# A two-layer attention and expert kernel: the low parts of half of the query weights and of all output weights move from VectorE to GpSimd

## What was changed

Six of the ten weight pieces (`wq` 2 and 3, `wo` 0 to 3) get their low part from GpSimd (`split_later`) and not from VectorE. They count on semaphores of their own, `later_hi` and `later_lo`; GpSimd makes them in order, after its constants and ahead of its per-group work, each after ScalarE's high part of the same piece. TensorE and the DMA queue wait on `later_lo` where they waited on `w_lo`. The last six waits on ScalarE's high parts and the six subtractions of 128 x 1024 leave VectorE's program.

```diff
--- before.py
+++ after.py
@@ -259,8 +259,24 @@
         wq_loaded = [sem(f"wq_loaded{g}") for g in range(KV)]
         wo_loaded = [sem(f"wo_loaded{g}") for g in range(KV)]
 
-        AT_WK, AT_WQ, AT_WV, AT_WO = 1, (2, 4, 5, 6), 3, (7, 8, 9, 10)
+        AT_WK, AT_WQ, AT_WV = 1, (2, 4), 3
         w_hi, w_lo = sem("w_hi"), sem("w_lo")
+        later_hi, later_lo = sem("later_hi"), sem("later_lo")
+        LATER_Q = 2
+
+        def wq_ready(eng, g):
+
+            if g < LATER_Q:
+                eng.wait_ge(w_lo, AT_WQ[g])
+            else:
+                eng.wait_ge(later_lo, g - LATER_Q + 1)
+
+        def wo_ready(eng, g):
+            eng.wait_ge(later_lo, KV - LATER_Q + g + 1)
+
+        def columns(g):
+            return slice(g * REP * HD, (g + 1) * REP * HD)
+
         ident_ready, masks_ready, filled = sem("ident_ready"), sem("masks_ready"), sem("filled")
         carry_zero = sem("carry_zero")
         half_ready = sem("half_ready")
@@ -322,12 +338,12 @@
                 load_x(1)
 
                 for g in range(KV):
-                    sp_.wait_ge(w_lo, AT_WQ[g])
+                    wq_ready(sp_, g)
                     sp_.dma_start(raw_wo[g], wo_rows[:, g * REP:(g + 1) * REP, :]).then_inc(wo_loaded[g], 16)
                 load_x(2)
                 load_res(0)
 
-                sp_.wait_ge(w_lo, AT_WO[-1])
+                wo_ready(sp_, KV - 1)
                 for out, src in ffn_loads:
                     sp_.dma_start(out, src).then_inc(ffn_loaded, 16)
                 with sp_.Fori(1, NG - 2) as i:
@@ -403,6 +419,18 @@
                     pool.memset(pad.bitcast(F32), 0.0).then_inc(consts_ready, 1)
                     pool.wait_ge(consts_ready, 3 + k)
 
+                def split_later(n, out, raw_, hi):
+
+                    pool.wait_ge(later_hi, n)
+                    pool.tensor_tensor(out, raw_, hi.bitcast(F32), ALU.subtract).then_inc(later_lo, 1)
+                    pool.wait_ge(later_lo, n)
+
+                for g in range(LATER_Q, KV):
+                    split_later(g - LATER_Q + 1, wq_sb[:, LO, :, columns(g)], raw_wq[g], wq_sb[:, HI, :, columns(g)])
+                for g in range(KV):
+                    heads = slice(g * REP, (g + 1) * REP)
+                    split_later(KV - LATER_Q + g + 1, wo_sb[:, LO, heads, :], raw_wo[g], wo_sb[:, HI, heads, :])
+
                 def rstd_of(i):
 
                     pool.wait_ge(var_ready, i + 1)
@@ -428,7 +456,7 @@
                     if g == 0:
                         pe.wait_ge(xt_lo, i + 1)
                     if isinstance(i, int) and i == 0:
-                        pe.wait_ge(w_lo, AT_WQ[g])
+                        wq_ready(pe, g)
                     for b in range(2):
 
                         need(pe, q_copied, 2 * s + b - 1)
@@ -512,7 +540,7 @@
                     if g == 0:
                         need(pe, y_read, i)
                     if isinstance(i, int) and i == 0:
-                        pe.wait_ge(w_lo, AT_WO[g])
+                        wo_ready(pe, g)
                     for t in range(TT):
                         for h in range(REP):
                             last = product(pe, yp[:, t * D:(t + 1) * D],
@@ -567,6 +595,7 @@
                 project_q(0, 1)
                 group(0, True, False)
                 pe.wait_ge(gate_loaded, 16)
+                wo_ready(pe, KV - 1)
                 with pe.Fori(1, NG - 1) as i:
                     group(i, False, False)
                 group(NG - 1, False, True)
@@ -588,8 +617,8 @@
 
             @block.scalar
             def _(act):
-                def split_hi(out, raw):
-                    act.activation(out, raw, ACT.Copy).then_inc(w_hi, 1)
+                def split_hi(out, raw, done=w_hi):
+                    act.activation(out, raw, ACT.Copy).then_inc(done, 1)
 
                 def split_experts(weights):
                     for out, src in weights:
@@ -695,11 +724,11 @@
                             split_experts(experts.split_low[g])
                         if first:
                             act.wait_ge(wo_loaded[g], 16)
-                            split_hi(wo_sb[:, HI, g * REP:(g + 1) * REP, :], raw_wo[g])
+                            split_hi(wo_sb[:, HI, g * REP:(g + 1) * REP, :], raw_wo[g], later_hi)
 
                 def split_q(g):
                     act.wait_ge(wq_loaded[g], 16)
-                    split_hi(wq_sb[:, HI, :, g * REP * HD:(g + 1) * REP * HD], raw_wq[g])
+                    split_hi(wq_sb[:, HI, :, columns(g)], raw_wq[g], w_hi if g < LATER_Q else later_hi)
 
                 xt_hi_of(0)
                 act.wait_ge(wk_loaded, 16)
@@ -851,8 +880,6 @@
                             split_experts(experts.split_up)
                         if not (last and g == 3):
                             maxes(*nxt)
-                        if first and g == 0:
-                            split_q(3)
                         if g == 2 and not last:
                             carry_k(i + 1)
                         if g == 1 and not first:
@@ -886,9 +913,6 @@
                             if g == 0:
                                 dve.wait_ge(e_lo, splits_seen[0])
                                 dve.memset(experts.down_a[HLAST:P, LO, HC - 1, :].bitcast(F32), 0.0).then_inc(keep.pad_zero, 1)
-                        if first:
-                            heads = slice(g * REP, (g + 1) * REP)
-                            split_lo(wo_sb[:, LO, heads, :], raw_wo[g], wo_sb[:, HI, heads, :], AT_WO[g])
 
                 step, splits_seen = [0], [0]
 
@@ -903,8 +927,7 @@
                     lo_part(out, raw, hi).then_inc(w_lo, 1)
 
                 def split_q(g):
-                    cols = slice(g * REP * HD, (g + 1) * REP * HD)
-                    split_lo(wq_sb[:, LO, :, cols], raw_wq[g], wq_sb[:, HI, :, cols], AT_WQ[g])
+                    split_lo(wq_sb[:, LO, :, columns(g)], raw_wq[g], wq_sb[:, HI, :, columns(g)], AT_WQ[g])
 
                 xt_lo_of(0)
                 split_lo(wk_sb[:, LO, :, :], raw_wk, wk_sb[:, HI, :, :], AT_WK)
@@ -917,7 +940,6 @@
                 v_lo_of(0)
                 normalise(0, 0, (1,))
                 v_copies(0)
-                split_q(2)
                 group(0, True, False)
                 with dve.Fori(1, NG - 2) as i:
                     group(i, False, False)
```

## The program it belongs to

```python
q = (x @ Wq).reshape(B, nb, WIN, HK, nrep, HD)
k = (x @ Wk).reshape(B, nb, WIN, HK, HD)
v = (x @ Wv).reshape(B, nb, WIN, HK, HD)
...
scores = jnp.einsum('bnqhrd,bnkhd->bnhrqk', q, kcat) * scale
scores = jnp.where(allowed[None, :, None, None], scores, NEG)
attn = jax.nn.softmax(scores, axis=-1)
out = jnp.einsum('bnhrqk,bnkhd->bnqhrd', attn, vcat)
out = out.reshape(B, T, H * HD)
return out @ Wo
...
x = _layernorm(x + _L0_attn_ref(x, Wq, Wk, Wv, Wo))
x = _layernorm(x + _L0_ffn_ref(x, ...))
```

## Baseline

| | |
|---|---|
| time, median of 3 runs | 1210.1 us (1209.6 to 1210.33) |
| the profiled execution, its own time | 1212.84 us |
| its span in the trace | 1211.0 us |
| TensorE matmul busy | 1176.1 us (97% of the span) |
| VectorE busy | 862.9 us (71%) |
| ScalarE busy | 634.3 us (52%) |
| GpSimd busy | 86.9 us (7%) |

### One profiled run, no edit

How to read it: one execution, slowest core, us unless ns; L and a number is a source line. 1 busy time by engine, 2 the same in 40 slices (tenths; PEclk the granted TensorE clock), 3 DMA queues, 4 the chain that set the end, 5 groups by cost and what they waited for, 6 DMA issues and landing times. The chain is left out here.

```text
span 1211.0 us, 24330 instructions
## 1 busy us (share of the span) xinstructions
PE 1176.1 (97%) x8389; PEld 1094.6 (90%) x8389; DVE 862.9 (71%) x2590; ACT 634.3 (52%) x1809; POOL 86.9 (7%) x111
## 2 busy tenths in 40 slices
PE   6999999999999999999999999799999999999996
PEld 6999999999999999999999998588888888888884
DVE  5776676676766766766766886767777787777776
ACT  5765665665655656656656665433333343343321
POOL 3000000000000000000000000211111211011000
PEclk9999999999999999999999999799999999999998
DMA  4131101101001001001001001100101011010001
GB/s 166 44 125 36 35 0 35 35 0 35 26 8 35 26 9 35 26 9 35 26 9 35 18 10 44 53 18 19 35 18 35 19 35 52 17 35 18 18 18 35
DMA packets 35258, 38.89 MB, mean 32 GB/s; under 512 B 2064, under 2 KB 30864, under 8 KB 35216
## 3 DMA queue, kind: packets, MB, share of 16 engines
q1 hardware_dynamic: 35216, 38.35, 9.7%
HBM read 25.76 MB, written 12.58 MB: 32 GB/s over the span
## 5 line engine op out<-in xcount | busy, mean ns | idle before, releaser
L617 ACT ACTIVATE attn_prob<-attn_neg_s,attn_neg_max 128x128 f32<-128x128 f32 x512 | 198.8, 390 | 117.8 <-DVE attn_neg_max L762 117.8
L96 PE MATMUL bank<-x1t_in,split_area 128*128 128x256 f32 x1920 | 247.3, 284 | 9.2 <-DVE split_area L738 7.7
L96 PEld LDWEIGHTS bank<-x1t_in,split_area 128*128 128x128 f32 x1920 | 234.3, 190 | 9.8 <-issue 9.6
L96 PE MATMUL bank<-attn_wo_sb,attn_o_sb 128*128 128x256 f32 x1536 | 192.1, 281 | 0.0
L96 PEld LDWEIGHTS bank<-attn_wo_sb,attn_o_sb 128*128 128x128 f32 x1536 | 183.8, 189 | 0.1
L738 DVE TENSOR_TENSOR turned<-bank,turned 128x512 fp32r<-128x512 f32 x128 | 82.4, 686 | 100.8 <-ACT turned L603 100.7
L1340 ACT ACTIVATE ffn_parts<-raw 128x512 fp32r<-128x512 f32 (+1 forms) x96 | 60.7, 632 | 169.8 <-DVE raw L1434 116.2
L603 ACT ACTIVATE turned<-bank 128x512 fp32r<-128x512 f32 x128 | 69.8, 594 | 131.1 <-PE bank L494 130.8
L483 PE MATMUL bank<-attn_kt,attn_q_sb 128*128 128x128 f32 x1024 | 126.3, 277 | 0.7 <-ACT attn_q_sb L625 0.7
L483 PEld LDWEIGHTS bank<-attn_kt,attn_q_sb 128*128 128x128 f32 x1024 | 120.6, 193 | 1.1 <-ACT attn_q_sb L625 0.9
L1330 ACT ACTIVATE raw<-bank 128x512 f32<-128x512 f32 (+1 forms) x96 | 57.1, 595 | 92.5 <-PE bank L96 92.5
(11 more groups left out here) (158 smaller groups left out, 1799.8 us busy)
## 6 DMA issues: line engine op xcount, KB each, us to landing
attn_xt_raw<-x_t SPq DMA_DIRECT2D x16, 256.0 KB, 2.7
attn_x_res<-x SPq DMA_DIRECT2D x16, 256.0 KB, 2.9
x_dram<-x_cur SPq DMA_DIRECT2D x16, 256.0 KB, 3.0
x1t_dram<-x1t_cur SPq DMA_DIRECT2D x16, 256.0 KB, 2.1
x1t_in<-x1t_dram SPq DMA_DIRECT2D x8, 512.0 KB, 3.8
ffn_x_res<-x_dram SPq DMA_DIRECT2D x8, 512.0 KB, 3.9
out<-ffn_summed SPq DMA_DIRECT2D x7, 512.0 KB, 3.2
raw<-wq SPq DMA_DIRECT2D x4, 512.0 KB, 8.5
```

The source lines that it names most:

```text
L96: last = eng.matmul(out, stationary(a, c), moving(b, c), start=start and m == 0, stop=stop and m == n - 1, skip_group_check=True)
L617: last = act.activation(out, src, ACT.Exp, bias=neg_max[:, n:n + 1], scale=-1.0, accum_out=row_sum[:, n:n + 1])
```

## Forecast, written ahead of the run

TensorE was taken to bound the kernel, full from 45 us on, so only earlier changes count: 1210.1 - 0.7 = 1209.4 us. With a possible clock gain and tenths from wo, it predicted 1209.2 us, between 1207.4 and 1211.0 us.

## Measured

Slower: a run takes 0.65% more time than it did.

The changed kernel takes 1217.65 us (median; 1217.33 to 1221.01) against 1210.1 us before: 1.0065 times as long, 95% interval 1.0052 to 1.0078. It is slower by about 7.5 us, where 1209.2 us was forecast.

A forecast was written before the change was run, and what follows sets the result against it.

The forecast's parts named there:

- The sum: Whole kernel: 1210.1 us less 0.7 us for the earlier chain gives 1209.4 us; the final prediction is 1209.2 us.
- Step 1: Before TensorE's first head outputs: without VectorE's wq 2 subtraction the chain starts 0.7 us earlier, wait 2.5 to about 1.8 us.
- Step 2: GpSimd much slower on 1024 columns, or slowing VectorE while both read the same memory: about 1212.6 us; slower given 0.05.
- Step 3: GpSimd's weight pieces after wq 2: they have several us of slack before TensorE wants them.
- Step 4: GpSimd's subtractions: 3.1 us per 1024 columns, estimated from 1.57 us for 512; wq 2 ready at 28.0 us, wanted at 28.70.
- Step 5: After TensorE's first wait: a shorter wait may spare about 3.4 us at clock 0.50, winning up to 1.7 us; chance a third.

## Afterwards

### Why the prediction of 1209.2 us was wrong: GpSimd holds VectorE, and TensorE waits in the wrong place

**The main cause, measured.** The changed kernel takes 1217.65 us against 1210.1 us before. The loss has two parts, both ahead of the end of group 0's norm. (1) GpSimd's subtractions of wq 2 and 3 run just when VectorE has to copy v within SBUF, and hold two of these copies for 2.86 and 2.79 us where they took 0.7; TensorE's wait for the head outputs grows from 2.5 to 5.2 us. (2) A new wait of TensorE for the last piece of wo stands ahead of the second group, and costs 2.1 us, some 7 us before the piece is used. With GpSimd merely started after the copies the kernel took 1210.51 us (six of ten executions below 1210.6 us, four above 1215.5 us), with that and the wait moved to its use 1209.79 us, 0.9997 times the kernel before (0.9984 to 1.0009), all six subtractions still on GpSimd. With the wq pieces alone given back to VectorE it took 1214.07 us: up to the end of group 0's norm, which comes 7.55 us late, about half of the loss belongs to wq (3.9 us), the rest to wo (3.6 us).

**The step that failed.** The sum took off 0.7 us for VectorE's lighter program and put at nothing what GpSimd's work would do to the two engines beside it: to VectorE's copies, and to TensorE through a new place of waiting. Measured, TensorE's first restart came 3.05 us later and not 0.7 us earlier, a new standstill of 2.1 us followed, and the lower clock behind both added some 2.4 us.

**Step 1, the chain to TensorE's wait begins earlier by 0.7 us because VectorE is free of wq 2: right in mechanism, void in the changed kernel.** The prediction saw that the low parts of the transposed probabilities waited for the subtraction of wq 2 (VectorE busy with it from 26.80 us, they at 27.94). It did not look at what VectorE does right before, between 24.8 and 26.8 us: three copies of v, in the very time at which GpSimd gets its first piece, as ScalarE's high part is ready at 24.9 us. In the trace of the changed kernel the low parts start at 30.99 us and not at 27.2. With GpSimd started after the copies they start at 27.25 us, and TensorE restarts at 34.94 us, 0.67 us earlier than before the change: the forecast 0.7 us, once the collision is out of the way. The time does not show it, as 1210.51 us and 1209.79 us are the kernel before within their intervals.

**Step 2, the chance that GpSimd slows VectorE: named, but with no price of its own.** The prediction gave a twentieth to any slower time, and its one price, 1212.6 us, was that of GpSimd being late with wq 2. The weights were in time (their product starts at 28.62 us, before the change at 28.70), and even a late wq 2 costs little: started 1.9 us later, GpSimd made TensorE wait 0.34 us. What cost was the hold on the copies. The two can be told apart because delaying GpSimd made the kernel faster.

**What the hold is.** A held copy ends about 0.5 us after the GpSimd instruction that was running (30.96 after 30.41 us). Cut into quarters, the same work holds a copy only 1.23 and 1.13 us, so a copy waits for an instruction and not for the end of GpSimd's work. It is no matter of the copy's fast form either: made as a maximum of two SBUF inputs, two of the three lasted 3.38 and 3.33 us, where the first took 1.21. Instructions with one input in PSUM and one in SBUF go on: in the kernel with GpSimd started after the copies, the low parts of the probabilities take 1.29 us for two while GpSimd works (from 26.83 to 31.68 us), against 1.28 us before the change. That is what the Trainium skill states in "SBUF — State Buffer", section "Who interferes with whom": VectorE and GpSimd share one pair of ports, taken for a whole instruction; a VectorE copy in a two-port mode, or an instruction with two SBUF inputs beside a GpSimd one that reads SBUF, needs it, and one with a single SBUF input outside those modes does not. This case's traces agree in all three, with the numbers just given, if the copy runs in such a mode; a trace does not name the mode, but the copy takes 0.68 us for what the maximum does in 1.21. The hold goes the other way too: the subtraction of wo 3, started while a copy was running, took 2.62 us and not 2.37.

**Step 3, "the later pieces have several us of slack": wrong for wo 3.** It holds up to the product that uses the piece, but TensorE waits for the piece earlier. The diff has a line that waits for it ahead of the loop, at 76 us, and GpSimd was done at 77.6 us, since ScalarE makes that high part last (from 73.75 us) and GpSimd needs twice VectorE's 1.2 us. With the wait moved to the product and nothing else changed, TensorE ran on, the product came 5 us after the piece was ready, and the kernel took 1215.47 us. The kernel before needed no such line: VectorE made wo 3 ahead of the probabilities' low parts in its own order. With the wait moved, 0.96 us of wait came back one step later; a copy of v of group 1 is still held there (2.85 us) by wo 3, and the low parts behind it come 1.04 us later than before the change. That this is its cause is read from the order of the work and was not tried alone.

**Step 4, GpSimd's 3.1 us per piece: too high, harmless.** It is 2.37 us alone, 2.43 us on average for wo, and 2.69 us for wq beside the copies. Doubling the time of 512 columns was no good scale, but the error lay on the safe side.

**Step 5, the clock.** The prediction gave a third of a chance to a shorter wait keeping the granted clock from falling. In the changed kernel the opposite came: with 5.2 and 2.1 us of standstill the granted clock was at or near 0.50 for more than 6 us around the first restart, and 0.81 to 0.85 on average over the 10 us around the second, and these came on top of the waits. TensorE's two restarts come 3.05 us late (38.66 - 35.61) and 5.97 us late (78.03 - 72.06), the norm of group 0 7.55 us late: the offset grew by 0.8 us between the restarts beside the new wait of 2.1 us, and by 1.6 us behind the second, mostly at the lower clock. With a wait of 1.2 us the clock did not fall in the profiled executions, which is what the prediction thought possible, and the kernel before had lost 1.7 us to it. But after 2.1 us it fell in one kernel and not in another, after 1.86 us it fell in the kernel with GpSimd's work in pieces, and after 2.60 us it stayed full in the one whose copies were maxima, so the length of the standstill alone does not decide it. What does is open.

### What to carry to other kernels

Before a piece of work goes to GpSimd, list what VectorE does in the time it will run, not only what it is relieved of: a VectorE instruction that copies within SBUF, or has both inputs there, stood still here until the GpSimd instruction ended, and where it feeds the critical chain much of GpSimd's duration is paid there (5.46 us of its work put off the end of the copies by 4.2 us, from 26.76 to 30.96 us). A wait on GpSimd's side that lets the short copies pass first is cheap where the moved work has slack (0.34 us of TensorE's time here); cutting the work into short instructions limits the hold but makes GpSimd slower. And a slack counts from where the consumer waits, so read every new wait in a diff for its place.

### What was unexpected of the hardware

- A 0.7 us copy on VectorE lasted up to 2.86 us beside GpSimd's subtraction of 2.4 us, and a 1.2 us maximum 3.38 us; in the profile the held instruction is a longer one, and not an idle engine.
- GpSimd needs 2.37 us for a subtraction of 128 x 1024, and 3.14 us for the same in four pieces that wait for one another.
- TensorE's granted clock fell to half behind standstills of 1.86, 2.1 and 2.5 us, and stayed full behind others of 1.2, 2.1 and 2.6 us.
